# VectorE's low parts of attended rows and the addition of the fourth output tile change places in a wide cross attention

## The edit

VectorE's `low_oT(3)`, the two low parts of unit 3, is put ahead of `add_y(3)`, the addition of the fourth output tile. Everything else, on this engine and on the others, stays as it is.

```diff
                 add_y(2)
+                low_oT(3)
                 add_y(3)
-                low_oT(3)
                 low_oT(2)
                 for m in range(ST, 2 * ST):
                     add_y(m)
```

## The computation

```python
q = (hidden_states @ Wq.T).reshape(bsz, q_len, H, HD).transpose(0, 2, 1, 3)
k = (cross_attention_states @ Wk.T).reshape(bsz, kv_len, KVH, HD).transpose(0, 2, 1, 3)
v = (cross_attention_states @ Wv.T).reshape(bsz, kv_len, KVH, HD).transpose(0, 2, 1, 3)
q = _rmsnorm(q, q_norm_w)
k = jnp.repeat(k, GROUPS, axis=1)
v = jnp.repeat(v, GROUPS, axis=1)
k = _rmsnorm(k, k_norm_w)
scores = jnp.einsum('bhqd,bhkd->bhqk', q, k) * scale
scores = scores + attention_mask[:, :, :, :kv_len]
probs = jax.nn.softmax(scores.astype(jnp.float32), axis=-1).astype(q.dtype)
out = jnp.einsum('bhqk,bhkd->bhqd', probs, v)
out = out.transpose(0, 2, 1, 3).reshape(bsz, q_len, H * HD)
return out @ Wo.T
```

## Where the time went without the edit

| | |
|---|---|
| time, median of 3 | 2277.39 us (2275.35 to 2278.05) |
| profiled execution: its time, its span | 2279.46 us, 2277.7 us |
| TensorE matmuls busy | 2199.8 us, 97% of the span |
| TensorE weight loads busy | 1737.9 us, 76% |
| VectorE busy | 1370.0 us, 60% |
| ScalarE busy | 1014.2 us, 45% |
| GpSimd busy | 886.7 us, 39% |
| mean granted TensorE clock | 0.996 |

### One profiled run, no edit

The page is one execution under the profiler, slowest core; times in us unless marked ns, Lnnn a source line. Parts: engine busy times, 40 slices in busy tenths (PEclk is TensorE's granted clock), DMA queues, the critical chain, the costliest instruction groups (busy, mean ns, idle before and its releaser), DMA issues. The chain is left out here.

```text
span 2277.7 us, 39464 instructions
## 1 busy us (share of the span) xinstructions
PE 2199.8 (97%) x15918; PEld 1737.9 (76%) x15918; DVE 1370.0 (60%) x2383; ACT 1014.2 (45%) x1734; POOL 886.7 (39%) x659
## 2 busy tenths in 40 slices
PE   7997999999999999999999999999999999999998
PEld 5675878778777787877877777888887677767776
DVE  7887533343333453334433558787795888888866
ACT  6774543545435454344543452101103656556532
POOL 3575231432414424143231345122123667777621
PEclk9999999999999999999999999999999999999999
DMA  4000111110112101111010122000002001000001
GB/s 163 2 20 21 56 38 38 38 57 19 38 38 75 57 19 38 38 38 56 20 38 35 42 70 89 0 0 0 0 1 75 20 1 44 20 26 11 2 1 74
DMA packets 23032, 80.65 MB, mean 35 GB/s; under 512 B 4048, under 2 KB 6224, under 8 KB 16720
## 3 DMA queue, kind: packets, MB, share of 16 engines
q1 hardware_dynamic: 22864, 78.28, 10.1%
HBM read 74.08 MB, written 4.19 MB: 34 GB/s over the span
## 5 line engine op out<-in xcount | busy, mean ns | idle before, releaser
L2552 PE MATMUL xat_TP<-shared_rounded 128*128 128x512 f32 x1024 | 322.6, 396 | 5.8 <-issue 5.8
L2226 POOL TENSOR_TENSOR xat_T<-xat_T,xat_mask 128x512 f32<-128x512 f32 x64 | 81.9, 1302 | 523.8 <-DVE xat_T L2316 523.8
L104 PE MATMUL xat_G<-xat_xnT_hi,shared_rounded 128*128 128x512 f32 x768 | 249.1, 397 | 0.0
L2213 POOL TENSOR_TENSOR shared_rounded<-shared_landing,shared_rounded 128x2048 fp32r<-128x2048 f32 x39 | 179.4, 4608 | 154.6 <-ACT shared_rounded L2070 154.6
L2552 PEld LDWEIGHTS xat_TP<-shared_rounded 128*128 128x128 f32 x1024 | 187.2, 188 | 58.3 <-issue 22.4
L2343 DVE TENSOR_TENSOR X<-X,xat_TP 128x512 f32<-128x512 f32 x128 | 86.9, 679 | 198.4 <-PE xat_TP L2552 198.4
L2307 DVE RECIPROCAL xat_q_inv_rms<-xat_OT 128x16 f32<-128x16 f32 x32 | 8.3, 258 | 322.3 <-PE xat_OT L2479 322.3
L2552 PE MATMUL xat_TP<-shared_rounded,xat_oT_lo 128*128 128x512 f32 x512 | 200.0, 391 | 0.0
L104 PE MATMUL ffn_H<-shared_rounded 128*128 128x448 f32 (+1 forms) x816 | 180.1, 369 | 3.5 <-DVE ffn_h_kept L1380 2.1
L1312 POOL TENSOR_TENSOR ffn_one_hot<-ffn_one_hot,ffn_block_rank 128x448 f32<-128x448 f32 x64 | 75.3, 1177 | 254.6 <-DVE ffn_one_hot L1361 254.6
L672 POOL TENSOR_TENSOR two_T<-two_T,two_row_max 128x512 f32<-128x512 f32 x128 | 131.3, 1047 | 110.0 <-DVE two_row_max L763 109.7
(11 more groups left out here) (362 smaller groups left out, 5030.3 us busy)
## 6 DMA issues: line engine op xcount, KB each, us to landing
shared_landing<-in_Cq_q SPq DMA_DIRECT2D x16, 1024.0 KB, 4.9
shared_landing<-in_Cq_o SPq DMA_DIRECT2D x16, 1024.0 KB, 4.8
shared_landing<-in_Cq_kv SPq DMA_DIRECT2D x8, 1024.0 KB, 7.8
shared_landing<-in_ctxT_paired SPq DMA_DIRECT2D x4, 1024.0 KB, 6.7
two_ctxT_raw<-in_ctxT SPq DMA_DIRECT2D x8, 512.0 KB, 3.7
shared_landing<-in_w1T SPq DMA_DIRECT2D x8, 448.0 KB, 3.9
shared_landing<-in_w SPq DMA_DIRECT2D x7, 512.0 KB, 3.5
out<-X SPq DMA_DIRECT2D x6, 512.0 KB, 3.0
```

The costliest lines, as they stand in the source:

```text
L104: last = eng.matmul(out, a, b, start=(n == 0), stop=(n == len(steps) - 1))
L2213: return eng.tensor_tensor(w[1][:, :, :], landed[:, :, :], w[0][:, :, :].bitcast(F32), ALU.subtract)
L2226: eng.tensor_tensor(T[:, n, :, :], T[:, n, :, :], mask[:, :].unsqueeze(1).to_broadcast([P, ROWS, SEQ]), ALU.add)\
L2552: last = eng.matmul(TP[m % 2][:, :], x, w, start=(n == 0), stop=(n == len(steps) - 1))
```

## Measured

Change in run time: -0.3%.

| | before | changed |
|---|---|---|
| time, median | 2278.05 us (7 runs, 2273.17 to 2282.08) | 2270.24 us (7 runs, 2268.49 to 2270.91) |
| profiled execution: its time, its span | 2279.46 us, 2277.7 us | 2270.24 us, 2268.5 us |
| TensorE matmuls busy | 2199.8 us | 2196.9 us |
| VectorE busy | 1370.0 us | 1371.5 us |

The ratio is 0.997, 95% interval 0.996 to 0.998, 7.8 us less by the medians.

The account below looks back on a forecast made before the run. TensorE was taken to bound the kernel, waiting once per pass on VectorE's order. Saving 0.42 us in each of 16 passes gives 6.7 us: 2277.4 - 6.7 = 2270.7 us, range 2268.7 to 2273.2.

Parts of the forecast that it names:

- What bounds the kernel there: Wide cross attention: TensorE bounds; 16 waits before an output product, at most 0.4 us each, 5.8 us together, ended by VectorE.
- When the low parts could be made: VectorE, unit 3: idle 4.55 us, it could begin the low parts at about 634.95 instead of 636.51.
- What the addition loses: Fourth output tile's addition moves from 635.90 to about 636.2, done near 636.9; sixth tile reads it near 640, about 3 us.
- Which low part counts: Fifth output tile: of two low parts made in 1.28 us from 636.51, the first is there at about 637.15.
- The sum: Fifth tile starts at 636.87 instead of 637.29, 0.42 us earlier; 16 passes give 6.7 us, idle time alone 5.8 us.
- The time: Whole kernel: the full gain reaches the end, 2277.4 - 6.7 = 2270.7 us; faster by over 0.2% has chance 0.87.
- The second pair of low parts: VectorE, behind the first pair: waits for ScalarE's copy from 636.98 as before.
- The way to a slower kernel: ScalarE's copy 3.5 us late each pass: addition delays sixth tile 0.5 us, 0.42 still lost, about 2285 us; slower 0.02.

## Review

### Why the prediction was right

The change puts two VectorE subtractions, which make the low parts that the fifth output product reads, ahead of the addition of the fourth output tile. The kernel went from 2278.05 to 2270.24 us (ratio 0.996 to 0.998), where 2270.7 us, range 2268.7 to 2273.2, had been predicted. The main cause: in each of 16 passes TensorE waited for the first low part, because VectorE first added a tile that nobody was waiting for. The profile shows that wait as 0.36 us of idle time; from the start of the value products (probabilities times values) ahead of it to the start of the fifth output product it was 1.49 us and is now 1.06 us. Those 16 waits, 5.8 us of idle time, are gone, and the stretch of the trace that holds them is 6.3 us shorter.

Point by point:

- What bounds the kernel there. The prediction said that it is TensorE, with one repeated wait per pass, put down to "issue", and that VectorE's order is what ends it. With one more VectorE operation, which occupies 0.59 us, in front of the low parts alone, the wait grew from 0.36 to 0.95 us and the kernel took 2286.76 us against 2278.45. So the wait follows what VectorE does ahead of the low parts, and is no cost of issuing.
- When the low parts could be made. The estimate was 1.81 us after the start of the value products whose result they correct, as soon as ScalarE's rounded copy (the high part) is there; the trace after shows 1.81 us. VectorE had been idle until the addition, and the low parts went into that idle time.
- What the addition loses. It was predicted to end at about 636.9, some 3 us before its reader. In the changed kernel it starts 3.02 us behind the start of the same value products, where 3.06 us had been worked out. With three more VectorE operations in front of the addition but behind the low parts it came 1.78 us later still; no wait appeared, and that kernel took 2272.73 us, with a stretch within 0.1 us of the change's.
- Which low part counts. The sum took the first one. With the first alone put ahead of the addition the kernel took 2273.03 us with no such wait, and the product started while the second was in the making.
- The sum. 16 times 0.42 us, 6.7 us, was predicted. The stretch gave 6.3 us, 0.39 us a pass: the fifth product starts 0.43 us earlier, but its first two matmuls take 0.73 us there instead of the 0.70 us they took right after the wait. With the new order in every other pass the stretch gave 3.1 us, so nothing is taken back from one pass to the next.
- The time. That the forecast met it within 0.5 us is in part luck. It started from 2277.4 us, the median of three executions, where seven gave 2278.05, and the medians fell by 7.8 us and not by 6.7. The 1.5 us that this is over the stretch of one pair of traces is not shown to be the change's: the executions of the kernel before spread over 9 us on their own, and the granted clock ahead of the attention, 0.53 in one profiled execution and 1.00 in the other over 3.3 us, goes with 1.4 us of the two spans' difference.
- The second pair of low parts. The prediction said that it waits for ScalarE's copy "as before". Before, it did not: it started at 637.71, behind the first pair without idle time, and only in the changed kernel does VectorE wait for that copy, 0.77 us. This misreading cost nothing, as TensorE has no wait there in either kernel.
- The way to a slower kernel. The prediction named a copy on ScalarE some 3.5 us late, which would hold up VectorE and then the sixth product, for 2285 us. It did not come about: ScalarE began the copy 1.18 us behind the value products' start in both traces. As told it does not hold either. The fifth product reads the first low part, which is made from that copy, so a copy 3.5 us late would put it off to about 639.2 in either order, and the sixth, some 2.8 us behind it, would find the addition done.

The wait had to be traced by what the product reads, as the row that shows it had another name each time: "issue" at 0.36 us, and with one more VectorE operation in front a ScalarE copy that the product does not read, at 0.95 us.

The Trainium skill, "PSUM — Partial Sum Buffer", section "Engine vs sequencer instructions", says that VectorE's queue is strictly first in, first out. The traces agree: with the addition first, the low parts were made behind it though their input had been there for about 1.6 us (634.9 to 636.51).

### What to carry to other kernels

On an engine that works in order, put the operation whose reader is next on the bottleneck engine ahead of one whose reader comes later, even where the later one's input is ready first; what to check is that the one now in front has its own input in time, and how much slack the other has. A wait put down to "issue" that repeats once per pass at one place is worth a look at the last operand to be written on each engine. A gain of 0.4 us a pass is read best from a stretch of the trace that holds all passes, as the times of whole runs spread wider than the sum of it.

### What the runs showed that was not expected

Most of the spread between executions of one kernel goes with the mean granted TensorE clock of the execution. The executions of the kernel before took 2282.1 us on average at 0.995, 2280.1 at 0.996, 2278.1 at 0.997, 2276.4 at 0.998 and 2273.8 at 0.999. A straight line in the clock, with one slope for all six kernels, leaves 0.8 us of scatter over their 63 executions. By this estimate 0.001 of clock goes with 1.9 us, and at equal clock the change takes 7.0 us less than before, three more VectorE operations behind the low parts 6.2 us less, one low part alone ahead 6.6 us less, the new order in every other pass 3.4 us less, and one more operation ahead of the low parts 9.0 us more. So most of the 2.5 and 2.8 us by which two of these medians lie above the change's goes with the clock. For the change, the three operations behind, every other pass and the one ahead, these differences also lie nearer to those of the stretches (6.3, 6.4, 3.1 and 9.4 us) than the differences of the medians do (7.8, 5.7, 4.0 and 8.3 us).

One wait in the attention is longer in one trace than in the five others. In the seventh of the 16 passes ScalarE, working in order, waits for the DMA of key and value weights that a later pass needs, with an exponential behind it, and through GpSimd the wait reaches TensorE: 0.7 us in the changed kernel, 2.8 us in the kernel with only one low part ahead of the addition. With one trace of each kernel it is not shown whether that belongs to the kernel or to the one execution. ScalarE in the changed kernel:

```profile
705.51 1.92 ACT L2189 ACTIVATE shared_rounded<-shared_landing 128x2048 fp32r<-128x2048 f32 x1 [0.66 <-DMA shared_landing<-in_Cq_kv]
```

In the kernel with one low part ahead, ScalarE, then TensorE, then busy time by engine and the granted clock, 0.83 over these ten microseconds:

```profile
710.29 1.92 ACT L2189 ACTIVATE shared_rounded<-shared_landing 128x2048 fp32r<-128x2048 f32 x1 [2.79 <-DMA shared_landing<-in_Cq_kv]
```

```profile
714.86 0.66 PE L2512 MATMUL xat_S<-ident,xat_T 128*128 128x128 f32 x4 [2.79 <-POOL xat_T L2232]
...
717.45 2.08 PE L2531 MATMUL xat_G<-shared_landing,xat_V 64*128 64x256 f32 x8
719.45 0.73 PE L2553 MATMUL xat_TP<-shared_rounded 128*128 128x512 f32 x2
```

```profile
710.00:720.00 10.00, 7.21 (x32) 4.88 (x31) 1.58 (x4) 3.94 (x5) 1.76 (x2) 0.83 0.01 2
```

After TensorE's wait of 2.79 us, behind work without a gap, eight matmuls of value products took 2.08 us there instead of 1.14, 1.8 times as long, near the ratio of the two levels of TensorE's clock, and the next value products took 1.14 us again. The stretch of that trace, 1072.2 us, is 3.3 us longer than that of the change. The longer wait makes 2.1 us of it; from the end of the wait to the product behind those value products TensorE took 4.59 us (714.86 to 719.45) against 3.05 in the changed kernel, 1.5 us more, which covers the rest.
